# Expert matmuls of a two-layer model on unsplit fp32 operands

### Which function is being tuned?

```python
logits = jnp.einsum('bld,ed->ble', x, gate_weight)
kth_val = jnp.sort(logits.reshape(-1))[expert_k - 1]
mask = (logits >= kth_val).astype(x.dtype)
gates = logits * mask
h = jax.nn.gelu(jnp.einsum('bld,ehd->bleh', x, w1) + b1, approximate=True)
y = jnp.einsum('bleh,edh->blde', h, w2) + b2.T[None, None]
out = jnp.einsum('blde,ble->bld', y, gates)
```

### What was edited?

The host arrays w1 and w2 are loaded once, at the start of phase 3, as plain fp32. The splits on GpSimd in phases 1 and 2, the copies in DRAM, and the high and low parts of the tokens and of the hidden chunks are gone. Every product of a chunk is one fp32 matmul. The hidden buffer has four slots in place of two (and four each of the parts). What follows is the diff's core.

```diff
@@ sync engine
-            sp.dma_start(raw, w1_in).then_inc(raw_in[0], 16)
-            for n in range(2 * PIECES):
-                sp.wait_ge(w_split, 2 * n + 2)
-                sp.dma_start(split_dram[...], halves[:, n % 2, :, :].bitcast(F32)).then_inc(w_stored[n % 2], 16)
-                if n == PIECES - 1:
-                    sp.dma_start(raw, w2_in).then_inc(raw_in[1], 16)
             sp.wait_ge(f_down, NT)
-            for half in range(2):
-                sp.wait_ge(w_stored[half], 16 * PIECES)
             for i in range(WPIECES):
                 at = at_tile(i, CHUNKS * P // WPIECES)
-                sp.dma_start(w1h[:, at].bitcast(F32), split_dram[0, :, at]).then_inc(w_in[0][i], 16)
-                sp.dma_start(w1l[:, at].bitcast(F32), split_dram[1, :, at]).then_inc(w_in[0][i], 16)
-                sp.dma_start(w2h[:, at].bitcast(F32), split_dram[2, :, at]).then_inc(w_in[1][i], 16)
-                sp.dma_start(w2l[:, at].bitcast(F32), split_dram[3, :, at]).then_inc(w_in[1][i], 16)
+                sp.dma_start(w1[:, at], w1_in[:, at]).then_inc(w_in[0][i], 16)
+                sp.dma_start(w2[:, at], w2_in[:, at]).then_inc(w_in[1][i], 16)
@@ GpSimd
-            def split(n):
-                ...
-                pool.tensor_copy(hi, src).then_inc(w_split, 1)
-                pool.wait_ge(w_split, 2 * n + 1)
-                pool.tensor_tensor(lo, src, hi.bitcast(F32), ALU.subtract).then_inc(w_split, 1)
@@ GpSimd phase1
-                if s == PIECES:
-                    split(s - 1)
...
-                if 1 <= s < PIECES:
-                    split(s - 1)
@@ GpSimd phase2
-                if s < PIECES:
-                    split(PIECES + s)
@@ GpSimd, after phase 3
             last_rstd(NT - 2)
-            for i in range(CHUNKS):
-                if i == RSTD_AT:
-                    last_rstd(NT - 1)
-                hidden_low_part(i)
+            last_rstd(NT - 1)
@@ ScalarE
-                act.activation(xh, ps[:, 1, :], ACT.Copy).then_inc(own_hi, 1)
+                act.activation(xo, ps[:, 1, :], ACT.Copy).then_inc(own_ready, 1)
...
-                    if i >= 2:
-                        act.wait_ge(m_lo, i - 1)
-                    act.activation(h32[:, i % 2, :], ps[:, 2 + i % 2, :], ACT.Gelu_apprx_tanh, bias=...).then_inc(m_gelu, 1)
-                    act.wait_ge(m_gelu, i + 1)
                     if i >= 4:
                         act.wait_ge(m_w2, i - 3)
-                    act.activation(hh[:, i % 4, :], h32[:, i % 2, :], ACT.Copy).then_inc(m_hi, 1)
+                    act.activation(h32[:, i % 4, :], ps[:, 2 + i % 2, :], ACT.Gelu_apprx_tanh, bias=...).then_inc(m_gelu, 1)
@@ VectorE
-                dve.tensor_tensor(xl, ps[:, 1, :], xh.bitcast(F32), ALU.subtract).then_inc(own_lo, 1)
@@ TensorE, first(c)
-                for i, (wt, xs) in enumerate(((w1h, xh), (w1h, xl), (w1l, xh))):
-                    mm = pe.matmul(ps[:, 2 + c % 2, :], wt[:, w], xs, start=(i == 0), stop=(i == 2))
-                mm.then_inc(m_w1, 1)
+                pe.matmul(ps[:, 2 + c % 2, :], w1[:, w], xo, start=True, stop=True).then_inc(m_w1, 1)
@@ TensorE, second(c)
-                pe.wait_ge(m_hi, c + 1)
-                for i, (wt, hs) in enumerate(((w2h, hh), (w2l, hh), (w2h, hl))):
-                    if i == 2:
-                        pe.wait_ge(m_lo, c + 1)
-                    mm = pe.matmul(ps[:, 4 + e % 2, :], wt[:, w], hs[:, c % 4, :], start=..., stop=...)
-                mm.then_inc(m_w2, 1)
+                pe.wait_ge(m_gelu, c + 1)
+                pe.matmul(ps[:, 4 + e % 2, :], w2[:, w], h32[:, c % 4, :], start=(j == 0), stop=(j == EC - 1)).then_inc(m_w2, 1)
```

More of the change, by code:

```diff
@@ L45 @@
 SIGN = [1, -1, -1, 1, 1, 1, 1, 1]
-SPLIT = 512
-PIECES = CHUNKS * P // SPLIT
 ARENA = 41840
@@ L70 @@
 WPIECES = 4
-RSTD_AT = 4
 FIRST_BANKS = (1, 2, 3, 4, 1, 6, 1, 6)
@@ L124, in build @@
         ps = ctx.enter_context(nc.psum_tensor("ps", [P, 8, 512], F32))
-        split_dram = nc.dram_tensor("expert_weights_split", [4, P, CHUNKS * P], F32, kind="Internal").ap()
         x = sb("x", [P, BLK, C])
@@ L195, in build @@
         int_raw = hidden_buffer[:, 0:3 * HIDDEN].bitcast(I32)
-        raw = cut("raw", CHUNKS * P)
-        halves = cut("halves", 2 * 2 * SPLIT, ("p (a k t) -> p a k t", dict(a=2, k=2)), R32)
         lat = cut("lat", L_COLS)[0:32, :]
+        after_ffn = used[0]
         used[0] = 0
@@ L207, in build @@
         rot = cut("rot", 2 * 2 * T, ("p (a t) -> p a t", dict(a=2)))
[L208 to L212, removed]
+        w1 = cut("w1", CHUNKS * P)
+        w2 = cut("w2", CHUNKS * P)
+        used[0] = after_experts = max(used[0], after_ffn)
         vx = cut("vx", 2 * TB * HEADS * SLOT, ("p (a n q i s) -> p a n q i s", dict(a=2, n=TB, q=HEADS // 2, i=2)))
@@ L223, in build @@
         used[0] = 0
-        xh = cut("xh", MT, None, R32)
-        xl = cut("xl", MT, None, R32)
+        xo = cut("xo", MT)
         search_values = cut("search_values", 1024)
-        h32 = cut("h32", 2 * MT, ("p (a t) -> p a t", dict(a=2)))
-        hh = cut("hh", 4 * MT, ("p (a t) -> p a t", dict(a=4)), R32)
-        hl = cut("hl", 4 * MT, ("p (a t) -> p a t", dict(a=4)), R32)
+        h32 = cut("h32", 4 * MT, ("p (a t) -> p a t", dict(a=4)))
         ye = cut("ye", 2 * MT, ("p (a t) -> p a t", dict(a=2)))
@@ L241, in build @@
         consts_in, weights_in, x_first_in, x_second_in, x_rest_in, latent_in = sem("consts_in"), sem("weights_in"), sem("x_first_in"), sem("x_second_in"), sem("x_rest_in"), sem("latent_in")
-        ints_in, raw_in = sem("ints_in"), [sem("expert_weights_1_in"), sem("expert_weights_2_in")]
+        ints_in = sem("ints_in")
         setup = sem("vector_setup_steps")
@@ L246, in build @@
         v_setup = sem("p3_v_zeros_and_ones")
-        w_split = sem("expert_weights_split_steps")
         axl_ready, wsteps = sem("p3_lo_ready"), sem("p3_weights_split_steps")
@@ L385, in build @@
         g_copied = sem("p4_logits_copied")
-        own_hi, own_lo = sem("p4_own_hi_ready"), sem("p4_own_lo_ready")
-        w_stored, w_in = [sem("expert_halves_stored0"), sem("expert_halves_stored1")], [[sem(f"{w}_piece{i}_in") for i in range(WPIECES)] for w in ("w1", "w2")]
+        own_ready = sem("p4_own_ready")
+        w_in = [[sem(f"{w}_piece{i}_in") for i in range(WPIECES)] for w in ("w1", "w2")]
         s_steps, s_counted, gates_ready = sem("search_vector_steps"), sem("search_counted"), sem("gates_ready")
         s_parts, s_ones = sem("search_partition_counts"), sem("search_ones_ready")
-        m_w1, m_gelu, m_hi, m_lo, m_w2 = sem("p4_w1_done"), sem("p4_gelu_ready"), sem("p4_hidden_hi_ready"), sem("p4_hidden_lo_ready"), sem("p4_w2_done")
+        m_w1, m_gelu, m_w2 = sem("p4_w1_done"), sem("p4_gelu_ready"), sem("p4_w2_done")
         m_y, m_turn, m_yT, m_sum, m_weighed, m_added, stored = sem("p4_expert_out_ready"), sem("p4_expert_out_turned"), sem("p4_expert_outT_ready"), sem("p4_gated_sums"), sem("p4_gated_products"), sem("p4_gated_products_added"), sem("p4_out_stored")
@@ L408, in _ @@
             sp.dma_start(int_raw, ints).then_inc(ints_in, 16)
-            sp.dma_start(raw, w1_in).then_inc(raw_in[0], 16)
-            for n in range(2 * PIECES):
-                sp.wait_ge(w_split, 2 * n + 2)
-                sp.dma_start(split_dram[n // PIECES * 2:n // PIECES * 2 + 2, :, at_tile(n % PIECES, SPLIT)].rearrange("k p t -> p k t"),
-                             halves[:, n % 2, :, :].bitcast(F32)).then_inc(w_stored[n % 2], 16)
-                if n == PIECES - 1:
-                    sp.dma_start(raw, w2_in).then_inc(raw_in[1], 16)
             sp.wait_ge(f_down, NT)
-            for half in range(2):
-                sp.wait_ge(w_stored[half], 16 * PIECES)
             for i in range(WPIECES):
                 at = at_tile(i, CHUNKS * P // WPIECES)
-                sp.dma_start(w1h[:, at].bitcast(F32), split_dram[0, :, at]).then_inc(w_in[0][i], 16)
-                sp.dma_start(w1l[:, at].bitcast(F32), split_dram[1, :, at]).then_inc(w_in[0][i], 16)
-                sp.dma_start(w2h[:, at].bitcast(F32), split_dram[2, :, at]).then_inc(w_in[1][i], 16)
-                sp.dma_start(w2l[:, at].bitcast(F32), split_dram[3, :, at]).then_inc(w_in[1][i], 16)
+                sp.dma_start(w1[:, at], w1_in[:, at]).then_inc(w_in[0][i], 16)
+                sp.dma_start(w2[:, at], w2_in[:, at]).then_inc(w_in[1][i], 16)
             sp.wait_ge(m_sum, EXPERTS * (TB - 1))
@@ L522, in last_norm @@
                                        ALU.subtract, ALU.mult).then_inc(x4_ready, 1)
-            def hidden_low_part(c):
-                pool.wait_ge(m_hi, c + 1)
-                pool.tensor_tensor(hl[:, c % 4, :], h32[:, c % 2, :], hh[:, c % 4, :].bitcast(F32), ALU.subtract).then_inc(m_lo, 1)
             def low_half(s, u):
@@ L644, in turned_last, with copy_own @@
                 act.activation(xT4, ps[:, 0, :], ACT.Copy).then_inc(g_hi, 1)
-            def own_high_part():
+            def copy_own():
```

(33 more changed lines are left out.)

### What did one profiled run look like?

One profiled execution on the slowest core, in us unless ns is written; L12 is line 12 of the kernel. 1 busy time (PEld: TensorE's weight loads), 2 busy tenths in 40 slices (PEclk: granted clock), 3 DMA queues, 4 the chain that ended last, 5 costly groups with the idle time before them and its releaser, 6 DMA issues.

```text
span 525.5 us, 11013 instructions; the slowest of 8 cores (501.1 to 525.5 us)
## 1 busy us (share of the span) xinstructions
PE 455.5 (87%) x4235; PEld 364.6 (69%) x4235; DVE 409.9 (78%) x960; ACT 280.4 (53%) x467; POOL 253.8 (48%) x251
## 2 busy tenths in 40 slices
PE   3789997559778699999999999999999997988771
PEld 1567776438658587788788888888887775866551
DVE  2699999798997746478898979798778645488997
ACT  3435443213232345467777776767767544468572
POOL 1246566253351625226367483746636503356564
PEclk9999999878999855589999999999999656789996
DMA  7911212621212794000000000000000000000000
GB/s 199 288 46 40 82 41 81 200 80 41 81 46 75 190 306 148 1 1 1 2 2 2 2 4 1 2 1 2 3 2 1 1 1 2 0 2 1 0 1 21
DMA packets 9987, 26.27 MB, mean 50 GB/s; under 512 B 816, under 2 KB 2352, under 8 KB 9680
## 3 DMA queue, kind: packets, MB, share of 16 engines
q1 hardware_dynamic: 9936, 25.57, 15.5%
HBM read 16.92 MB, written 8.65 MB: 49 GB/s over the span
## 4 chain that ended last, share of the span: by engine, by line
PE 54%; DVE 26%; issue 9%; POOL 5%; ACT 1%; DVEq 0%; POOLq 0%; ACTq 0%
PE ps L1319 16%; PE ps L1334 11%; PE ps L1292 10%; DVE search_halves L1118 3%; PE ps L1303 2%; DVE rec L819 2%; DVE xn L332 2%; PE ps L1348 2%; PE ps L1394 2%; DVE sa L816 2%; DVE small L1131 2%; PE ps L1362 2%; PE ps L1379 2%; PE ps L1409 2%; PE ps L361 1%
## 5 line engine op out<-in xcount | busy, mean ns | idle before, releaser
L959 DVE SCALAR_TENSOR_TENSOR probs<-ps,cst 128x768 f32<-128x768 f32 x128 | 117.5, 951 | 56.3 <-PE ps L1319 55.6
L656 ACT ACTIVATE probs<-probs 128x768 f32<-128x768 f32 x128 | 107.8, 844 | 70.3 <-DVE probs L959 69.2
L534 POOL TENSOR_TENSOR dense<-rot,dense 128x512 fp32r<-128x512 f32 x64 | 81.9, 1285 | 118.0 <-ACT dense L664 117.9
L1319 PE MATMUL ps<-dense 24*128 24x256 f32 (+1 forms) x1536 | 94.1, 309 | 0.5 <-DVE probs L959 0.5
L1319 PEld LDWEIGHTS ps<-dense 24*128 24x128 f32 x1536 | 84.5, 211 | 13.2 <-issue 11.5
L1334 PE MATMUL ps<-probs,vx 128*32 128x256 f32 (+1 forms) x1024 | 63.1, 371 | 1.0 <-ACT ot L740 0.4
L527 POOL TENSOR_TENSOR hl<-h,hh 128x512 fp32r<-128x512 f32 x32 | 41.1, 1285 | 28.6 <-ACT hh L681 28.4
L664 ACT ACTIVATE dense<-rot 128x512 fp32r<-128x512 f32 x64 | 39.9, 624 | 25.0 <-DVE rot L934 22.6
L934 DVE TENSOR_TENSOR rot<-ps,cst 128x512 f32<-128x512 f32 x64 | 43.6, 683 | 5.7 <-PE ps L1292 5.7
L321 POOL TENSOR_TENSOR rstd<-vareps,minus_half 128x4 f32<-128x4 f32 x24 | 24.5, 1020 | 48.4 <-DVE vareps L314 48.2
L1334 PEld LDWEIGHTS ps<-probs,vx 128*32 128x32 f32 x1024 | 30.0, 119 | 24.9 <-issue 10.1
(11 more groups left out here) (182 smaller groups left out, 999.9 us busy)
## 6 DMA issues: line engine op xcount, KB each, us to landing
expert_weights_split<-halves SPq DMA_DIRECT2D x16, 512.0 KB, 2.9
raw<-w_dram SPq DMA_DIRECT2D x2, 2048.0 KB, 12.2
w1h<-expert_weights_split SPq DMA_DIRECT2D x4, 512.0 KB, 12.9
w1l<-expert_weights_split SPq DMA_DIRECT2D x4, 512.0 KB, 14.2
w2h<-expert_weights_split SPq DMA_DIRECT2D x4, 512.0 KB, 15.3
w2l<-expert_weights_split SPq DMA_DIRECT2D x4, 512.0 KB, 16.8
cst<-consts_dram SPq DMA_DIRECT2D x1, 833.5 KB, 9.6
wts<-weights_in_dram SPq DMA_DIRECT2D x1, 576.0 KB, 7.4
```

What stands on the lines that cost most here:

```text
L534: pool.tensor_tensor(dense[:, b, 1:4:2, g, :], rot[:, u % 2, :].rearrange("p (k t) -> p k t", k=2), dense[:, b, 0:4:2, g, :].bitcast(F32), ...
L656: act.activation(p, p, ACT.Exp, scale=12.0 ** -0.5).then_inc(a_p, 1)
L959: dve.scalar_tensor_tensor(probs[:, k % 4, 2 * pair:2 * pair + 2, :], ps[:, 2 + 2 * pair:4 + 2 * pair, 0:KEPT], -CLIP, limits, ALU.max, AL ...
L1319: mm = pe.matmul(ps[:, 2 + h, at:at + T - first_key], dense[rows, b, keys, g, first_key:first_key + P], dense[rows, b, queries, g, first_k ...
```

### How fast was the old version?

| | |
|---|---|
| time before, median of 2 runs | 528.6 us (527.26 to 529.94) |
| profiled execution, its own time | 527.25 us |
| span of its slowest core (core 1) | 525.5 us |
| spans of the 8 cores | 501.1, 525.5, 504.1, 503.7, 522.5, 503.7, 506.8, 523.1 us |
| mean granted TensorE clock of the cores | 0.946, 0.894, 0.946, 0.946, 0.899, 0.941, 0.947, 0.906 |
| busy on core 1: TensorE, VectorE, ScalarE, GpSimd | 455.5, 409.9, 280.4, 253.8 us |
| chain of waits by engine | TensorE 54%, VectorE 26%, issue 9%, GpSimd 5% |

### What was predicted before the run?

The prediction took VectorE to carry the order in the gated layer and TensorE to bound the search after the change; 528.6 us less 11 us early and 2 us late gave about 515 us, range 500 to 530.

### Did it help?

The edit saved 8.1% of the run time.

The kernel after takes 482.5 us (median of 11 executions: ten within 481.5 to 484.0, one at 503.4) against 528.8 us before (median of 10): ratio 0.919, 95% interval 0.915 to 0.923. The ratio leaves out executions in a slower state, so it is not the quotient of the two medians. The metric is the slowest of 8 cores, and the cores tell more than it does. Before, the profiled execution had five cores at 501 to 507 us and three at 522 to 526 us; after, all eight lie at 477 to 480 us.

A forecast was written before the change was run, and what follows sets the result against it.

The forecast's parts named there:

- VectorE's groups of four normalising operations: Gated-layer stages, 85 to 160 us: without GpSimd's splits, 3.87 and 2.40 us become 1.2 us; 12 us before TensorE's part.
- An unsplit product: Expert matmuls: one fp32 matmul of 512 columns takes 0.86 us against 0.70 us for three split; 64 products grow 10 us.
- The search becomes bound by TensorE: Search for the k-th logit: three products and a count, about 3.0 us, 17 times, 51 us against 52.6 us.
- The lead-in before the search: Stage before the search: loses 2 us on TensorE and gains as much on VectorE.
- 528.6 - 11 - 2 = 515 us: Whole kernel: time before, less the early and the late gain, gives about 515 us.
- early gain of 11 us: Gated-layer stages: GpSimd's 16 splits go, VectorE is no longer stretched; forecast as 10 to 12 us.
- late one of 2 us: Lead-in and search: dearer unsplit products against shorter VectorE counts; net 0 to 3 us gained.
- The slower way: Search: TensorE without pause, granted clock halves; 60 half-speed us add some 25 us, 540 us in all; slower 0.09.

### Why was the prediction partly right and missed the time?

The main cause of the measured 46 us is the end of GpSimd's 16 weight splits in the first two phases. With 14 of the 16 splits, their loads and their stores taken out of the kernel before, and the three split matmuls and the 8 MB load kept, the kernel took 491.0 us against 527.5 us. It acts twice. About 15 us are work: VectorE's normalising operations are no longer stretched by GpSimd. About 22 us are clock: without the splits the attention starts 14 us earlier, and there the cores no longer stay at the lower clock level for 48 us and again for 31 us, which at least one of eight cores did in 21 of 22 executions of kernels with the splits (told by spans 12 us or more above the median core) and in 2 of 20 without them. The remaining 8 us are the late part, unsplit products without GpSimd's low parts: alone, with the splits kept, it took the kernel to 519.4 us.

- *VectorE's groups of four normalising operations shrink from 3.87 and 2.40 us to 1.2 us, which gives 12 us early, less up to 2 us for TensorE's own work.* Right in kind, too small in size: they take 1.1 us, and core 0, which had no long stretch at half clock, gains 14.4 us ahead of the attention, 3.7 us in the mixer and 10.7 us in the gated layer. The kernel after with GpSimd's split operations put back, without their stores, has the old lengths again and takes 517.4 us.
- *An unsplit product takes 0.86 us against 0.70 us.* Right: 0.86 us in the chain of waits, two records each.
- *The search becomes bound by TensorE, about 51 us against 52.6 us.* Right in kind: 49.8 us against 53.2 us, and the 10.4 us that TensorE waited for counts became 11.7 us that VectorE waits for TensorE.
- *The lead-in before the search gains nothing.* A missed term: it went from 19.0 to 15.4 us. Below are VectorE's normalising operations there, core 0, before and then after. GpSimd's low parts had stretched them as the splits did early, by more than the products cost.

```profile
420.51 4.22 DVE L1037 TENSOR_SCALAR xn<-x,moments,rstd 128x128 f32<-128x128 f32 x4
...
430.88 3.19 DVE L1037 TENSOR_SCALAR xn<-x,moments,rstd 128x128 f32<-128x128 f32 x4 [0.90 <-POOL rstd L511]
```

```profile
406.10 1.11 DVE L973 TENSOR_SCALAR xn<-x,moments,rstd 128x128 f32<-128x128 f32 x4
...
413.42 1.12 DVE L973 TENSOR_SCALAR xn<-x,moments,rstd 128x128 f32<-128x128 f32 x4 [0.96 <-POOL rstd L466]
```

- *528.6 - 11 - 2 = 515 us.* This is the step that failed. It took an early gain of 11 us and a late one of 2 us off the time of the slowest core and kept that core's attention as it was: the time at half clock had no term. The table of cores stood on the page: three at about 523 us with a clock of 0.90, five at about 504 us with 0.945. The missing term measured 22.4 us (attention of 251.1 us on core 1 against 228.7 us on core 0, with 58 us more at half clock). The gain of 13 us was 33 us too small: 22 us are this term, 8 us are the work, which gave 14.4 and 7.0 us on core 0, and the rest is mostly that slow cores gained more behind the attention (9.6 us on core 1). Had the sum gone by the cores without long stretches, some 504 us less 13 us, with the half-clock time as a question of its own, the estimate would have been about 491 us or, with 22 us of it kept, 513 us. The range of 500 to 530 us had no room for the first. Nothing on the page before told which of the two it would be, so that the change removed this time is luck: 0.9 us of idle VectorE work ahead of the attention, added to the kernel after, brings a slow core back in two of five executions.
- *The slower way: unsplit products leave TensorE no pause, and the clock falls in the search.* It did not: on core 0 of the kernel after the granted clock is 1.00 from 420 to 460 us with TensorE busy 39.5 of 40 us.

What is shown is that delay alone moves the clock's stretches: with 0.9 us of such idle work the kernel took 487.7 us, with 1.8 us 499.7 us. What sorts the cores in the traces is where the clock falls against the work. On 64 cores of eight kernels, all five that fell 9.24 to 9.29 us ahead of their first score matmul stayed low for 47.8 us, and none of the 38 at 7.9 to 9.05 us stayed low for more than 20.5 us. Why these places, and what puts a core there, stays open.

### What carries over to other kernels?

Before summing gains on a kernel of many cores, compare the cores: a slow core with a lower granted clock carries time that belongs to no instruction and that a small shift of the schedule can bring or remove. Estimate on a core without it, and give the clock a term and a chance of its own. A helper engine that is off the path can still hold one that is on it, so look for operations of one shape whose lengths differ, and see what GpSimd does beside the long ones.

### What did the runs show of the hardware?

- TensorE can stay at its lower level while it works without a pause: 20.00 of 20 us busy at a granted 0.50 on core 1 of the kernel before, where core 0 of the same execution, on the same code, was at 0.96. The Trainium skill says in "TensorE: Matmul & The Clock Gate", Part 1, that the throttled state is the default and that activity releases it. The fall agrees: on all 64 traced cores it came 1.6 to 4.7 us after the matmul before a wait of 3.35 us. The release agrees less well, and the measurement decides: it came 17.1, 20.5, 23.9, 27.3, 30.7, 41 or 47.8 us after the fall on different cores, though from the first score matmul, at most 9.8 us after the fall, TensorE ran attention's small matmuls (24 rows) with no pause but one of 0.5 us.
- VectorE operations stretch by GpSimd's instruction, not by a factor: the three-column operation of 159 ns took 159 to 1284 ns beside GpSimd operations of 1287 ns. The int16 counts between them kept their 476 ns.
- 8 MB in place of 4 MB loaded at the start of the attention made no difference (481.7 us against 482.5 us).
- All eight cores of the kernel after ran at a granted 1.00 from 404 to 471 us, the search's fp32 matmuls included; no trace here has a level other than 0.50 and 1.00.
